# Layer norm stage of a fused transformer block: small VectorE operations merged or moved, unit order, Hadamard matmul bursts and butterfly slots changed

## The diff under test

QQ is computed for four tiles at once, in two products, instead of tile by tile; ONEP once for all tiles, at step 13. The four `diag` products move to ScalarE, and ScalarE takes the second square root (SD2) behind the normalised tile of its step instead of ahead of it. ScalarE copies its second half of `x0` ahead of the square root of the step. Tiles 3 and 7 leave PSUM one step earlier than they did, behind the tile before them; the `suh` products go from step 8 to step 13. The units `s1` go ahead by one step, and two `q` units move ahead of step 12. The `fw` matmuls all come behind the units of step 13, 2 behind the first and 5 behind each of six others, instead of at most 4 behind each of nine units. The butterfly pairs are spread over more items, from item 1 of a group on.

```diff
-    put(5, ("s1", 0, 0, 0), ("k", 0, 0, 0))
+    put(4, ("s1", 0, 0, 0))
+    put(5, ("k", 0, 0, 0))
     put(6, ("k", 0, 1, 0))
     put(7, ("v", 0, 0, 0))
-    put(8, ("v", 0, 1, 0))
-    put(9, ("s1", 0, 1, 0), ("k", 0, 0, 1))
-    put(10, ("k", 0, 1, 1))
-    put(11, ("v", 0, 2, 0), ("v", 0, 3, 0))
-    put(12, ("q", 0, 0, 0), ("q", 0, 1, 0))
+    put(8, ("s1", 0, 1, 0), ("v", 0, 1, 0))
+    put(9, ("k", 0, 0, 1))
+    put(10, ("k", 0, 1, 1), ("v", 0, 2, 0))
+    put(11, ("v", 0, 3, 0), ("q", 0, 0, 0), ("q", 0, 1, 0))
...
-    slots = [16 * g + j for g in (1, 2) for j in (3, 6, 7, 8, 9, 10, 11, 14)]
+    slots = [16 * g + j for g in (1, 2) for j in (1, 3, 5, 7, 7, 8, 8, 9, 9, 10, 10, 11, 11, 12, 12, 14)]
-    return [(slots[n // 2], a, b, (0, 1)) for n, (a, b) in enumerate(pairs)]
+    return [(slots[n], a, b, (0, 1)) for n, (a, b) in enumerate(pairs)]
...
+        EVAC = {i: [i - 2] for i in range(2, NTILE + 2)}
+        for i in (4, 8):
+            EVAC[i], EVAC[i + 1] = [i - 2, i - 1], []
...
-        for u, cnt in zip(AFTER[12] + AFTER[13], (4, 4, 2, 4, 4, 4, 4, 3, 3)):
+        for u, cnt in zip(AFTER[13], (2, 5, 5, 5, 5, 5, 5)):
...
# VectorE, step i
-                if 2 <= i < NTILE + 2:
-                    h_out(i - 2)
+                for j in EVAC.get(i, [])[:1]:
+                    h_out(j)
...
-                    v.tensor_scalar(col(QQ, i), col(MV, 2 * i + 1), col(RSTD, i), col(RSTD, i),
-                                    op0=ALU.mult, op1=ALU.mult).then_inc(v_qq, 1)
-                    v.tensor_scalar(col(ONEP, i), col(RSTD, i), 1.0, None, op0=ALU.add).then_inc(v_on, 1)
                     if i % 4 == 3:
...
-                        for q in range(4):
-                            v.tensor_scalar(diag[q], identf_s, col(RS2, 4 * s + q), None,
-                                            op0=ALU.mult).then_inc(v_dg, 1)
+                        v.tensor_mul(col(QV, i - 3, 4), var_all[:, i - 3:i + 1, 1], rstd).then_inc(v_qv, 1)
+                        v.wait_ge(v_qv, sg + 1)
+                        v.tensor_mul(col(QQ, i - 3, 4), col(QV, i - 3, 4), rstd).then_inc(v_qq, 1)
+                        v.wait_ge(a_sd2, sg + 1)
+                        v.reciprocal(col(RS2, i - 3, 4), col(SD2, i - 3, 4)).then_inc(v_r2, 1)
+                for j in EVAC.get(i, [])[1:]:
+                    h_out(j)
                 if i in (4, 8, 12):
                     tables(i // 4 - 1)
-                if i == 8:
+                if i == NTILE + 1:
+                    v.tensor_scalar(col(ONEP, 0, NTILE), col(RSTD, 0, NTILE), 1.0, None,
+                                    op0=ALU.add).then_inc(v_on, NTILE)
...
# ScalarE, step i (own_last and own_first: the copies of x0 that stood here, in halves)
+                out = [j for j in EVAC.get(i, []) if j >= 4]
+                if out:
+                    own_last(out[0])
                 if i < NTILE:
                     s.wait_ge(v_ag, i + 1)
                     s.activation(col(SD, i), col(MV, 2 * i + 1), AF.Sqrt, bias=eps_ln).then_inc(a_sd, 1)
...
+                if out:
+                    own_first(out[0])
...
                     s.activation(xn_buf(i), xstage[i], AF.Identity, bias=col(NMR, i),
                                  scale=col(RSTD, i)).then_inc(a_xn, 1)
+                    if i % 4 == 3:
+                        sg = i // 4
+                        s.wait_ge(v_qq, sg + 1)
+                        s.activation(col(SD2, i - 3, 4), col(QQ, i - 3, 4), AF.Sqrt, bias=eps_rms).then_inc(a_sd2, 1)
...
+                        for q in range(4):
+                            s.activation(diag[q], identf_s, AF.Copy, scale=col(RS2, 4 * sg + q)).then_inc(a_dg, 1)
+                for j in out[1:]:
+                    own_last(j)
+                    own_first(j)
```

More of the change, by code:

```diff
@@ L263, in build_nc @@
                                                 sem("v_rs"), sem("v_nm"))
-        v_qq, v_on, v_r2, v_dg, v_hev, v_tab = (sem("v_qq"), sem("v_on"), sem("v_r2"), sem("v_dg"),
+        v_qv, v_qq, v_on, v_r2, v_hev, v_tab = (sem("v_qv"), sem("v_qq"), sem("v_on"), sem("v_r2"),
                                                 sem("v_hev"), sem("v_tab"))
@@ L275, in build_nc @@
                                           sem("a_ao"))
-        a_s1p = sem("a_s1p")
+        a_s1p, a_dg = sem("a_s1p"), sem("a_dg")
         a_s1o, a_aff, a_g, a_zh = sem("a_s1o"), sem("a_aff"), sem("a_g"), sem("a_zh")
@@ L367, in col @@
             return stats_s[:, base + i: base + i + n]
-        MV, SD, RSTD, NMR, QQ, ONEP, SD2, RS2, BN = 0, 24, 36, 48, 60, 72, 84, 96, 108
+        MV, SD, RSTD, NMR, QQ, ONEP, SD2, RS2, BN, QV = 0, 24, 36, 48, 60, 72, 84, 96, 108, 156
+        var_all = stats_s[:, MV:MV + 24].rearrange("p (i two) -> p i two", two=2)
         def bank(b, lo=0, hi=512):
@@ L725, in prog_tensor @@
                     for q in range(4):
-                        t.wait_ge(v_dg, i - 3 + q + 1)
+                        t.wait_ge(a_dg, i - 3 + q + 1)
                         mm = t.matmul(bank(5, q * 128, q * 128 + 128), onesf_s, diag[q], start=True, stop=True)
@@ L921, in prog_vector @@
                                     op0=ALU.mult, op1=ALU.mult).then_inc(v_nm, 1)
-                    v.tensor_scalar(col(QQ, i), col(MV, 2 * i + 1), col(RSTD, i), col(RSTD, i),
-                                    op0=ALU.mult, op1=ALU.mult).then_inc(v_qq, 1)
-                    v.tensor_scalar(col(ONEP, i), col(RSTD, i), 1.0, None, op0=ALU.add).then_inc(v_on, 1)
                     if i % 4 == 3:
[L926 to L932, removed]
-                        for q in range(4):
-                            v.tensor_scalar(diag[q], identf_s, col(RS2, 4 * s + q), None,
-                                            op0=ALU.mult).then_inc(v_dg, 1)
+                        sg, rstd = i // 4, col(RSTD, i - 3, 4)
+                        v.wait_ge(v_rs, i + 1)
+                        v.tensor_mul(col(QV, i - 3, 4), var_all[:, i - 3:i + 1, 1], rstd).then_inc(v_qv, 1)
[5 more added lines that the diff above has]
+                    h_out(j)
                 if i in (4, 8, 12):
                     tables(i // 4 - 1)
-                if i == 8:
+                if i == NTILE + 1:
+                    v.tensor_scalar(col(ONEP, 0, NTILE), col(RSTD, 0, NTILE), 1.0, None,
+                                    op0=ALU.add).then_inc(v_on, NTILE)
                     v.wait_ge(d_h, 16)
@@ L1100, in heads_out, with own_last, own_first @@
                 s.copy(ao_tile(j // 2, j % 2 * 512, 512), bank(6 + j % 2)).then_inc(a_ao, 1)
+            def own_last(j):
+                s.wait_ge(t_tr, j + 1)
+                src = lnp[j % 2].rearrange("p (f t) -> p f t", f=16)
+                s.copy(x0_all[:, 8:16, (j - 4) * 128:(j - 3) * 128], src[:, 8:16, :]).then_inc(a_x0, 1)
+            def own_first(j):
+                s.wait_ge(v_hev, 2 * j + 1)
+                src = lnp[j % 2].rearrange("p (f t) -> p f t", f=16)
+                s.copy(x0_all[:, 0:8, (j - 4) * 128:(j - 3) * 128], src[:, 0:8, :]).then_inc(a_x0, 1)
             for i in range(NTILE + 4):
+                out = [j for j in EVAC.get(i, []) if j >= 4]
+                if out:
+                    own_last(out[0])
                 if i < NTILE:
@@ L1105, in prog_scalar @@
                     s.activation(col(SD, i), col(MV, 2 * i + 1), AF.Sqrt, bias=eps_ln).then_inc(a_sd, 1)
[L1106 to L1113, removed]
+                if out:
+                    own_first(out[0])
                 if i < NTILE:
-                    if i % 4 == 3:
-                        s.wait_ge(v_qq, i + 1)
-                        s.activation(col(SD2, i - 3, 4), col(QQ, i - 3, 4), AF.Sqrt, bias=eps_rms).then_inc(a_sd2, 1)
                     s.wait_ge(v_nm, i + 1)
@@ L1123, in prog_scalar @@
                                  scale=col(RSTD, i)).then_inc(a_xn, 1)
+                    if i % 4 == 3:
+                        sg = i // 4
+                        s.wait_ge(v_qq, sg + 1)
+                        s.activation(col(SD2, i - 3, 4), col(QQ, i - 3, 4), AF.Sqrt, bias=eps_rms).then_inc(a_sd2, 1)
+                        s.wait_ge(v_r2, sg + 1)
+                        s.wait_ge(d_const, 32)
+                        if sg >= 1:
+                            s.wait_ge(t_bc, sg)
+                        for q in range(4):
[3 more added lines that the diff above has]
+                    own_first(j)
                 for n in AFTER.get(i - 1, []):
```

## What the kernel has to compute

```python
xn = _layernorm(x, axis=-1)                       # x: (2, 4096, 2048)
x = x + attn(xn, ...) + ffn(xn, ...)
# attn: h = xn * rsqrt(mean(xn*xn) + 1e-6) * norm_w
#   Q, K, V = h @ W.T + h @ A.T @ B.T / 16        # LoRA of rank 16
#   rope(Q), rope(K); softmax in a causal window of 512 keys, 16 heads of 128
#   return xn + lora_proj(out, wo, oA, oB)
# ffn: y = fwht(xn * SU_ug) / 64; silu(y @ W_gate.T * s) * (y @ W_up.T * s)
#   fwht(... * SU_dp) / 64 @ W_down.T * s
```

## The kernel as it stood

| what | value |
|---|---|
| time, median of 3 | 2189.77 us (2189.25 to 2194.93) |
| profiled execution | 2193.38 us, span 2191.8 us, cores 2172.4 to 2191.8 us |
| TensorE, VectorE, ScalarE busy | 97%, 39%, 26% |
| TensorE busy in 0:60, 60:80, 80:100 us | 25.56, 12.59, 16.56 us |
| TensorE busy in 100:140, 140:160 us | 40.00, 17.16 us |
| VectorE busy in 20:40, 60:80 us | 18.55, 17.86 us |
| TensorE granted clock in 60:80, 80:100, 100:120 us | 0.83, 0.91, 1.00 |
| the 16 products `suh` on VectorE (L943), step 8 | 2.69 us |
| QQ and ONEP of one tile on VectorE (L922, L924) | 0.27 and 0.14 us |
| four `diag` products on VectorE (L934) | 0.87 us |

### One profiled run, no edit

How to read it: one execution, slowest core, us unless ns; L and a number is a source line. 1 busy time by engine, 2 the same in 40 slices (tenths; PEclk the granted TensorE clock), 3 DMA queues, 4 the chain that set the end, 5 groups by cost and what they waited for, 6 DMA issues and landing times.

```text
span 2191.8 us, 32750 instructions; the slowest of 8 cores (2172.4 to 2191.8 us)
## 1 busy us (share of the span) xinstructions
PE 2120.1 (97%) x11672; PEld 1081.8 (49%) x11672; DVE 856.1 (39%) x1753; ACT 574.8 (26%) x953; POOL 77.0 (4%) x148
## 2 busy tenths in 40 slices
PE   3799999999999999999999999999999899999999
PEld 2556656765674334444444444444444344444444
DVE  7757775456554310122242224432412595020202
ACT  4655566566666201111111111111111100000000
POOL 1000000000000000000000000000000000000000
PEclk9999999999999899999999999999999999999999
DMA  9432253222228644333333333333333544646461
GB/s 257 105 66 40 48 128 58 40 40 48 48 35 187 178 129 93 77 77 77 77 77 77 77 70 69 69 69 73 77 77 77 122 90 89 139 88 140 91 136 49
DMA packets 41179, 195.33 MB, mean 89 GB/s; under 512 B 4864, under 2 KB 5376, under 8 KB 23872
## 3 DMA queue, kind: packets, MB, share of 16 engines
q0 software_dynamic: 18992, 134.95, 33.8%
q1 hardware_dynamic: 22032, 58.29, 7.8%
HBM read 307.18 MB, written 20.97 MB: 150 GB/s over the span
## 4 chain that ended last, share of the span: by engine, by line
PE 91%; DVE 3%; issue 2%; DMA 2%; ACT 1%; DVEq 0%; SPq 0%; ACTq 0%
PE pU L819 20%; PE pL L819 13%; PE pU L623 12%; PE pM L819 7%; PE pU L607 6%; PE pU L843 5%; PE pU L683 4%; PE pN L843 4%; PE pL L843 4%; PE pU L854 2%; PE pM L843 2%; DMA big<-xs 2%; PE pN L666 1%; PE pM L652 1%; PE pN L854 1%
## 5 line engine op out<-in xcount | busy, mean ns | idle before, releaser
L819 PE MATMUL pU<-rx,rw 128*128 128x512 bf16 x2064 | 458.5, 380 | 4.7 <-DMA rx<-x1scr 4.7
L819 PEld LDWEIGHTS pU<-rx,rw 128*128 128x128 bf16 x2064 | 202.3, 98 | 250.1 <-issue 8.2
L623 PE MATMUL pU<-big,rw 128*128 128x512 bf16 x1280 | 311.7, 379 | 0.0
L819 PE MATMUL pL<-rx,rw 128*128 128x512 bf16 x1360 | 303.8, 379 | 0.0
L1033 DVE SCALAR_TENSOR_TENSOR big<-pU,wscup_su,gring 128x512 bf16<-128x512 f32 x86 | 64.6, 751 | 436.4 <-ACT gring L1176 419.9
L819 PEld LDWEIGHTS pL<-rx,rw 128*128 128x128 bf16 x1360 | 133.1, 98 | 160.5
L607 PE MATMUL pU<-rw,big 128*128 128x256 bf16 x1536 | 195.9, 274 | 0.0
L623 PEld LDWEIGHTS pU<-big,rw 128*128 128x128 bf16 x1280 | 116.3, 98 | 110.3 <-issue 1.3
L964 DVE CUSTOM_DVE_ANT_0 pL<-pL,rx 128x640 f32<-128x640 f32 x128 | 106.5, 832 | 140.0 <-PE pL L642 139.9
L607 PEld LDWEIGHTS pU<-rw,big 128*128 128x128 bf16 x1536 | 145.6, 98 | 21.0 <-issue 0.8
L843 PE MATMUL pU<-rw,big 128*128 128x512 bf16 x552 | 150.3, 381 | 3.0 <-DVE big L1019 3.0
(11 more groups left out here) (179 smaller groups left out, 1969.7 us busy)
## 6 DMA issues: line engine op xcount, KB each, us to landing
rw<-wupT POOLq DMA_DIRECT2D x32, 1024.0 KB, 8.3
rw<-wgT POOLq DMA_DIRECT2D x32, 1024.0 KB, 9.9
rw<-wdT POOLq DMA_DIRECT2D x32, 1024.0 KB, 9.1
big<-xs SPq DMA_DIRECT2D x9, 1024.0 KB, 14.2
rw<-wkT POOLq DMA_DIRECT2D x8, 1024.0 KB, 10.4
rw<-wvT POOLq DMA_DIRECT2D x8, 1024.0 KB, 10.4
rw<-wqT POOLq DMA_DIRECT2D x8, 1024.0 KB, 10.3
big<-xs SPq DMA_DIRECT2D x16, 512.0 KB, 24.2
```

Source lines behind the costliest of these rows:

```text
L623: t.matmul(bank(bk), wslot(s, f * 256 + a * 128, f * 256 + a * 128 + 128), h_tile(f, hc, 512), start=(f == 0), stop=False)
L819: mm = t.matmul(bank(r % 6), wslot(s, c0, c0 + 128), x1_tile(f, half * 512, 512), start=(f == 0), stop=(f == 15))
```

## Expected

TensorE's idle time in the first 300 us was taken to count; -4.8 (first stage) + 7.5 (bursts) - 1.5 (slots) = +1.2 us, within the noise, so 2189.5 us, range 2183 to 2195.

## Measured

The kernel needs nearly the same time, 0.40% more.

| | before | after |
|---|---|---|
| time, median of 6 runs | 2190.06 us | 2199.76 us |
| ratio | | 1.0040 (1.0029 to 1.0052) |
| profiled execution | 2193.38 us | 2200.09 us |
| span, mean of the 8 cores | 2182.4 us | 2192.5 us |
| last transpose of tile 10 starts, mean of cores | 93.8 us | 91.7 us |

The whole loss, 10.1 us in the mean span, is there when the first scores start (158.9 - 148.8 = 10.1 us). Medians of the experiments further down include some disturbed runs, so I compare by the ratios, which leave those out.

A forecast was written before the change was run, and what follows sets the result against it.

The forecast's parts named there:

- The burst term: Hadamard bursts of 5 behind K, Q and V units: the fifth matmul waits for the first's evacuation, loss 7.5 us.
- The gain of the first stage: Up to tile 10: tile 7 evacuated earlier, s1 filling TensorE's idle time, and less VectorE work gain 4.8 us together.
- VectorE's relief: First stage: VectorE's saved work is largely spent waiting for ScalarE, leaving a gain of 1 us.
- the term of 3.8 us: Tile 7 evacuated a step earlier and s1 filling the idle time let TensorE be up with tile 10, gain 3.8 us.
- The butterfly slots: Attention items: thinner butterfly slots remove part of the 2.8 us that scores wait for the exponential, gain 1.5 us.
- The other side that I named: VectorE's relief not eaten by ScalarE: steps 8 to 11 shorten, tile 10 4 us sooner still, 2183 us; 0.15 for faster.

## Review

### Why the prediction was wrong

I forecast 2189.5 us, no change; it took 2199.8, slower by 0.4%. **The main cause is the Hadamard matmuls in bursts of five over four PSUM banks** (a burst is what stands in a row behind one unit of projection matmuls). The fifth of each burst waits until the bank of the first is evacuated, and behind the longest waits TensorE's clock is halved for some microseconds. Put alone into the kernel before, the bursts of five make it 0.58% slower (0.40 to 0.76); with bursts of four in the changed kernel the first attention scores start 10.3 us sooner and the kernel is at 0.9986 of the one before (0.9972 to 1.0000); with a fifth bank and bursts of five it is at 0.9996 (0.9974 to 1.0018).

- **The burst term (forecast as a loss of 7.5 us): mechanism right, size wrong; it measured 11.7 us.** (From the first Hadamard matmul to the first scores, mean of the cores, the old kernel took 148.8 - 111.1 = 37.7 us, of which 7.1 were two units that now stand ahead; the new one takes 158.9 - 116.6 = 42.3, so 42.3 - 30.6 = 11.7.) I forecast waits of 1.2 us where ScalarE frees the bank behind a K or Q unit, 3.2 where VectorE does, and 0.6 behind V units. The trace has idle times of 1.23, 3.13, 0.76, 0.30, 1.23 and 3.14 us. Each wait also costs 0.16 us more than its idle time, since matmuls overlap (0.38 us long, 0.22 apart) and the next one could have started before the last ended: the first five waits together come to 7.46 us by starts (1.39, 3.30, 0.92, 0.46, 1.39) against the 6.8 forecast. The last one was to cost 0.7 us, because the first scores waited there anyway, and cost 3.30 - 1.61 = 1.7 us by starts.
- **No term of the sum held the clock, and it cost 2.0 us more in the mean.** After the wait of 3.13 us at 131.09 us, most of the stretch up to 137.93 us ran at the lower level: on core 1, the slowest, a V unit took 6.46 us from 131.47, instead of the 3.70 of the next one (5.3 to 6.6 us on the eight cores, 5.7 in the mean). The matmul behind each of the first five late ones also started 0.12 to 0.22 us later than usual, 0.76 us together. On core 1 that is 7.46 + 1.69 + 0.76 + 2.76 = 12.7 us, against 43.28 - 30.62 = 12.7 measured; in the mean 7.46 + 1.69 + 0.76 + 1.96 = 11.9 against 11.7. The granted clock of 120:140 us was 0.83 on core 1, and 1.00 with bursts of four. The Trainium skill ("TensorE: Matmul & The Clock Gate", in "A second HAM failure mode: psum-queue depth-cycling") tells of kernels that idle briefly between matmul groups when they go round their PSUM banks, and lose clock by it; this trace agrees in that TensorE waits for a bank between matmuls and the lower clock follows (16 matmuls in 3.62 us instead of 1.91), though here it took single waits of about 3 us and not frequent short ones. The slow unit behind the last wait (5.30 us instead of 3.62) cost next to nothing, since the second scores had waited 1.39 us for the exponential before and now did not: from the first scores to the second it took 5.79 us, before 5.56.
- **The gain of the first stage (forecast 4.8 us): 1.6 us.** In this stage tiles of 128 rows are normalised and TensorE transposes them. I had counted 3.8 us for evacuating a tile earlier and moving the `s1` units (the LoRA input) ahead, and 1 us for relieving VectorE. The step that failed is that tile 10 would be ready as early as before (88.68 us), so that TensorE's lateness of 3.8 us would be won in full. TensorE's wait for tile 9 did fall from 4.84 to 1.12 us, but tile 10 became ready at 90.37. ScalarE is the reason: VectorE can evacuate its second half of a tile only when ScalarE has copied its own, and ScalarE stood behind a normalised tile, the s1 outputs and a V output, so VectorE waited 2.17 and 2.06 us, where it had waited 0.31. I had seen that ScalarE would eat VectorE's relief, and still kept the old time for tile 10. Over the cores tile 10's transposes start 2.1 us sooner and the work up to the first Hadamard matmul is done 1.6 us sooner: it starts at 116.6 us, where the old kernel, with the 7.1 us of units that now stand ahead of it (a Q unit of 3.67 and an s1 unit of 3.45), would have been at 111.1 + 7.1 = 118.2. With the early evacuation and the earlier s1 units undone, and bursts of four, hardly any of this gain went: counted from the start of tile 7's statistics the first Hadamard matmul came 0.1 us later than with them (66.0 against 65.9 us, before the change 67.6). So the term of 3.8 us was worth about 0.1 there, and the rest of the change, counted at 1 us, about 1.6. That split rests on one trace of each kernel.
- **The butterfly slots (forecast a gain of 1.5 us): 1.0 us.** The waits of scores for the exponential in 165 to 320 us fell from 2.8 to 1.8 us, by 0.9 to 1.4 us on every core.
- **The sum.** 11.7 - 1.6 - 1.0 = 9.1 us, against 9.7 measured in the medians and 10.1 in the mean span. All three misses point the same way: 4.2 us from the bursts and the clock, 3.2 from the first stage, 0.5 from the slots. The forecast had the loss and the gain cancel, and gave "slower by over 0.3%" only 0.09. The two terms were not equally sure: that of the bursts came from ends of instructions in a trace, that of the first stage assumed that the other engines stay where they are.
- **The other side that I named, faster through VectorE's relief, did not come.** VectorE's busy time from 60 to 80 us fell by 3.0 us and TensorE's rose by 1.6. VectorE's relief, with the other changes of this stage but without the early evacuation, brought about 1.6 us at the first Hadamard matmul, by the count from tile 7's statistics; tile 10 did not come the 4 us sooner of that case.

### What to carry to other kernels

When matmuls rotate over n PSUM banks, keep a burst at n or less, unless the engines that free the banks have nothing ahead of them: count from the last matmul of the unit to the evacuation of the burst's first bank, with everything that stands before it in the evacuating engine's program (here, behind a K or Q unit, 1.9 us on ScalarE and 3.8 on VectorE, against 0.9 us for four matmuls). A wait of some 3 us on a dense TensorE is to be priced above its length, for the clock that it can cost behind it: with the bursts of five over four banks, 31 of 32 waits of 3.1 to 3.4 us (two on each core, in two traces) were followed by slow matmuls, and the unit behind took 1.1 to 2.9 us longer. And relief of one engine pays only as far as the engine that it shares a buffer with keeps pace.

### What the hardware showed that I had not expected

- The granted clock fell to half behind waits of about 3 us in a stage that was otherwise dense: behind 3.13 us in the changed kernel (core 1) and 3.41 us with the bursts of five alone (core 5), 16 V matmuls took 3.62 us both times, and 1.91 us at the full level. In the changed kernel the stretch behind the last wait, of 3.14 us, was slow too, 16 matmuls in 5.30 us instead of 3.62. The length of the wait does not decide it alone: with the bursts of five alone, core 7 waited 3.42 us and its matmuls stayed fast, and with a fifth bank one wait of 2.92 us was followed by slow matmuls on five cores and by fast ones on three. No matmul behind the bursts' waits of 0.3 to 1.2 us was slow.
- Four products of 128x128 in float32 take 1.28 us on ScalarE, where VectorE took 0.87 for them: moved work got longer by half.
